# First self attention in two 64-row halves: even and odd heads on their own rows, maxima rows 22 apart

### Which function is being tuned?

```python
x_norm = modulate(_ln(x), shift_a, scale_a)
qkv = x_norm @ W_qkv + b_qkv
q, k, v = ...                                 # 16 heads of 8
attn_w = softmax(einsum('bhqd,bhkd->bhqk', q, k) * scale)
attn_out = einsum('bhqk,bhkd->bhqd', attn_w, v)
x = x + gate_a * (attn_out @ W_proj + b_proj)
# then cross attention and MLP; layer 1: windowed self attention, top-16 cross attention, SwiGLU;
# layer 2: self attention with rotary tables and a block mask, cross attention, MLP; layer 3: cross attention
```

### What was edited?

- Each pair of heads gets all 128 rows: the even head rows 0 to 63, the odd head rows 64 to 127. The six products of a head start at rows 3, 11, 25, 33, 47 and 55 of its half; the rows between them are free, and of these rows 0, 22 and 44 (and 66, 88, 110) carry the maxima, one transfer for a unit and half as before, with rows 22 apart.
- `QS` holds 8 pairs instead of 16 heads. The query copy is one plain copy; the key copy adds a bias that is 1 on the six maxima rows, which replaces GpSimd's memset.
- Maxima and scores multiply over 64 rows. An item is now four products of 128 columns. Items are ordered group 2n, group 2n+1 for each key tile; the first product of the even item goes out with it, the rest alternate even, odd. The even item is counted ready with its last product, behind the odd one's third.
- A value sum covers two groups of one key tile.
- `spread_out` holds 3,072 columns for queries and as many for keys; GpSimd zeroes the query part and makes four of the twelve identity copies, behind its first rstd; ScalarE makes five, VectorE three. Its products write 128 rows.
- SELF2's queries lie as pair, half of the columns for each parity; its products run over 128 rows.
- TAKEN, BANK_DIGITS, FILL_DIGITS and LOAD_LATER are new; LOAD_LATER has 10 entries, before 12.

```diff
-SPREAD_SLOTS = 25
-SPREAD_AT = {"k": (0, 4, 6), "q": (19, 9, 14)}
+STACK_ROWS = P // 2
+PRODUCT_AT = (3, 11, 25, 33, 47, 55)
+MAXIMA_STEP = 22
+MAXIMA_ROWS = slice(0, 5 * MAXIMA_STEP + 1, MAXIMA_STEP)
...
 def item_range(s):
-    return [(g, kt, j) for g in range(G) for kt in range(T if s == SELF0 else 1) for j in range(HG // HI[s])]
+    if s == SELF0:
+        return [(2 * n + odd, kt, 0) for n in range(G // 2) for kt in range(T) for odd in range(2)]
+    return [(g, 0, j) for g in range(G) for j in range(HG // HI[s])]
...
-LOAD_LATER = [0, 48, 114, 65, 50, 19, 10, 17, 11, 30, 72, 24]
+LOAD_LATER = [0, 4, 52, 49, 36, 12, 4, 20, 43, 8]
...
-        spread_out = sb("spread_out", [P, H2, SPREAD_SLOTS, 2 * D], BF16)
+        spread_out = sb("spread_out", [P, 2, H2, 3, 2, STACK_ROWS], BF16)
-        QS = sb("QS", [P, H, S], BF16)
+        QS = sb("QS", [P, H2, S], BF16)
-        mparts = sb("mparts", [P, NS, TH, 2, 3, H2], BF16)
+        mparts = sb("mparts", [P, NS, TH, 2, 2, 3, PAIRS_A_BANK], BF16)
...
-                    sp.dma_start(QS[QK_ROWS:ROWS, half * H2:(half + 1) * H2, b * SH:(b + 1) * SH], mT[:, b, half, :])\
+                    sp.dma_start(four(QS, half, slice(b * SH, (b + 1) * SH), MAXIMA_ROWS), mT[:, b, half, :])\
                       .then_inc(s_ms[b][half], 16)
...
-            pool.memset(KS[QK_ROWS:ROWS, :, :].bitcast(F32), TWO_ONES).then_inc(s_ones, 1)
-            pool.wait_ge(s_ones, 1)
+            pool.memset(spread_q.bitcast(F32), 0.0).then_inc(s_zeros_q, 1)
 
             def constants():
+                pool.wait_ge(s_ident, 16)
+                pool.wait_ge(s_zeros, 1)
+                pool.wait_ge(s_zeros_q, 1)
+                for i, part in ((1, 2), (0, 1), (0, 2)):
+                    set_spread(pool.tensor_copy, s_spread_rest, i, part)
...
-            for at in (12, 13, 19, 20, 21):
-                act.copy(spread_out[:, :, at, :], eye_by_pair).then_inc(s_spread_q, 1)
+            for part in (0, 1):
+                set_spread(act.copy, s_spread_k, 1, part)
...
-                    act.copy(KS[0:QK_ROWS, x[2], :], src[0:QK_ROWS, :]).then_inc(empty, 1)
+                    if x[2] == 0:
+                        act.wait_ge(s_ones, 1)
+                    act.activation(KS[:, x[2], :], src[:, :], ACT.Identity, bias=ones_rows_of_keys[:, :]).then_inc(empty, 1)
                 if x[0] == "qstack" and x[1] == BOTH:
-                    if x[2] == 0:
-                        act.wait_ge(s_odd, 1)
-                    for odd in range(2):
-                        ins = act.activation(QS[0:QK_ROWS, 2 * x[2] + odd, :], src[0:QK_ROWS, :], ACT.Identity,
-                                             scale=odd_rows[0:QK_ROWS, odd:odd + 1])
-                    ins.then_inc(empty, 1)
+                    act.copy(QS[:, x[2], :], src[:, :]).then_inc(empty, 1)
...
-            dve.memset(spread_all, 0.0).then_inc(s_zeros, 1)
+            dve.memset(spread_k, 0.0).then_inc(s_zeros, 1)
...
+                dve.tensor_reduce(ones_rows_of_keys[:, :], ident[:, MAXIMA_ROWS], AX, ALU.add).then_inc(s_ones, 1)
...
+                            pe.wait_ge(s_spread_rest, 4)
...
-                    ins = pe.matmul(to[:, :], QS[0:QK_ROWS, h, at:at + P], KS[0:QK_ROWS, h // 2, :],
+                    ins = pe.matmul(to[:, :], QS[rows_of(h % 2), h // 2, at:at + P], KS[rows_of(h % 2), h // 2, :],
                                     start=True, stop=True)
...
+                    odd = g % 2
+                    if not odd and kt == 0:
+                        pe.wait_ge(s_ms[b][g // 2], 16)
+
+                    def product(to, odd, i):
+                        pair, r = g // 2 * PAIRS_A_BANK + i, rows_of(odd)
+                        return pe.matmul(to[:, i * SH:(i + 1) * SH], KS[r, pair, kt * P:(kt + 1) * P],
+                                         QS[r, pair, b * SH:(b + 1) * SH], start=True, stop=True)
+
+                    if not odd:
+                        product(to, 0, 0)
+                        return
+                    even = bank(("ex", x[1], g - 1, kt, 0))
+                    for i in range(HI[s]):
+                        if i:
+                            ins = product(even, 0, i)
+                        if i == HI[s] - 1:
+                            ins.then_inc(scored.sem, 1)
+                        ins = product(to, 1, i)
```

More of the change, by code:

```diff
@@ L52, with rows_of_part, rows_of @@
 K_PART = [0, 1, 2, 0, 1, 0]
-SPREAD_SLOTS = 25
-SPREAD_AT = {"k": (0, 4, 6), "q": (19, 9, 14)}
[L57 to L60, removed]
+STACK_ROWS = P // 2
+PRODUCT_AT = (3, 11, 25, 33, 47, 55)
+MAXIMA_STEP = 22
+MAXIMA_ROWS = slice(0, 5 * MAXIMA_STEP + 1, MAXIMA_STEP)
+assert all(row % STACK_ROWS not in range(at, at + D) for row in range(P)[MAXIMA_ROWS] for at in PRODUCT_AT)
+assert [row // STACK_ROWS for row in range(P)[MAXIMA_ROWS]] == [0, 0, 0, 1, 1, 1]
+def rows_of_part(i, part):
+    return [at for at, of in zip(PRODUCT_AT, (Q_PART, K_PART)[i]) if of == part]
 H2 = H // 2
 PAIRS_A_BANK = 4
-QK_ROWS = 2 * len(Q_PART) * D
-ROWS = QK_ROWS + 3
+def rows_of(odd):
+    return slice(odd * STACK_ROWS, (odd + 1) * STACK_ROWS)
 GROUP_ROWS = P // G
@@ L427, with scores_ended_by @@
 TURNS = [x[1] for x in PE_ORDER if takes_output(x)]
+def scores_ended_by(x):
+    _, u, g, kt, j = x
+    if u[0] != SELF0:
+        return [x]
+    return [("ex", u, g - 1, kt, j), x] if g % 2 else []
+SCORED = [y for x in ITEMS for y in scores_ended_by(x)]
 MATCHES = [(x[1], x[2] - 1 if x[0] == "tk" else NBLOCKS[TOPK16] - 1) for x in DVE_ORDER
@@ L711, in spread, with set_spread, four @@
         def spread(i, part, pair):
[L713 to L723, removed]
+            return spread_out[:, i, pair, part].rearrange("p o r -> p (o r)")
+        spread_q, spread_k = [spread_out[:, i].rearrange("p h n o r -> p (h n o r)") for i in range(2)]
+        spread_all = spread_k
+        eye_by_pair = ident[:, :].rearrange("p (o d h) -> p h o d", o=2, h=H2)
+        def set_spread(copy, sem_, i, part):
+            for at in rows_of_part(i, part):
+                copy(spread_out[:, i, :, part, :, at:at + D], eye_by_pair).then_inc(sem_, 1)
+        def four(stack, n, to, rows_=slice(0, P)):
+            return stack[rows_, n * PAIRS_A_BANK:(n + 1) * PAIRS_A_BANK, to]
         def heads(ap):
@@ L1150, in do @@
                     (s, b), half = x[1:]
-                    heads_, n = slice(half * H2, (half + 1) * H2), TQ[s]
+                    heads_ = slice(half * H2, (half + 1) * H2)
                     maxima = maxima_of(x[1])
                     dve.wait_ge(emptied_by_vector.sem, emptied_by_vector[maxima[(half + 1) * len(maxima) // 2 - 1]])
-                    best, rest = mmax[:, b, 0:n, heads_], mres[:, b, 0:n, heads_]
-                    part = [mparts[:, b, 0:n, half, i, :] for i in range(3)]
+                    best, rest = [ap[:, b, 0, heads_].rearrange("p (j o) -> p o j", o=2) for ap in (mmax, mres)]
+                    part = [mparts[:, b, 0, half, :, i, :] for i in range(3)]
                     link(dve.tensor_scalar(part[0], best, -1.0, None, ALU.mult))
@@ L1413, in piece @@
                                 pe.wait_ge(done.sem, done[(key, BOTH)])
-                            ins = pe.matmul(to[0:QK_ROWS, :], spread(i, part, n),
+                            ins = pe.matmul(to[:, :], spread(i, part, n),
                                             parts[:, i, part, :, :].rearrange("p b q -> p (b q)"),
@@ L1421, in piece @@
                             for part in range(3):
-                                ins = pe.matmul(to[0:QK_ROWS, j * SH:(j + 1) * SH], spread(i, part, n * PAIRS_A_BANK + j),
+                                ins = pe.matmul(to[:, j * SH:(j + 1) * SH], spread(i, part, n * PAIRS_A_BANK + j),
                                                 parts[:, i, part, u[1], :], start=part == 0, stop=part == 2)
@@ L1598, in score @@
                 if s == SELF0:
-                    first = g * HG + j * HI[s]
-                    if first % H2 + kt == 0:
-                        pe.wait_ge(s_ms[b][first // H2], 16)
-                        pe.wait_ge(s_ones, 1)
-                    for pair in range(HI[s] // 2):
-                        h = first + 2 * pair
-                        at = slice(pair * 2 * SH, (pair + 1) * 2 * SH)
-                        ins = pe.matmul(to[:, at].rearrange("p (h q) -> p h q", h=2),
-                                        KS[0:ROWS, h // 2, kt * P:(kt + 1) * P],
-                                        QS[0:ROWS, h:h + 2, b * SH:(b + 1) * SH], start=True, stop=True)
+                    odd = g % 2
[15 more added lines that the diff above has]
+                        ins = product(to, 1, i)
                 else:
@@ L1648, in parts_of_items @@
                 def parts_of_items():
-                    for item in items:
-                        for i in range(HI[s]):
-                            yield item, item[4] * HI[s] + i
```

(13 more changed lines are left out.)

117 lines of the change are left out of this document (57 added, 60 removed).

### What did one profiled run look like?

One profiled execution on the slowest core, in us unless ns is written; L12 is line 12 of the kernel. 1 busy time (PEld: TensorE's weight loads), 2 busy tenths in 40 slices (PEclk: granted clock), 3 DMA queues, 4 the chain that ended last, 5 costly groups with the idle time before them and its releaser, 6 DMA issues.

```text
span 289.2 us, 8117 instructions; the slowest of 8 cores (286.7 to 289.2 us)
## 1 busy us (share of the span) xinstructions
PE 261.1 (90%) x2912; PEld 181.6 (63%) x2912; DVE 213.6 (74%) x867; ACT 199.3 (69%) x556; POOL 89.7 (31%) x140
## 2 busy tenths in 40 slices
PE   7789899999999999999988999866999999878775
PEld 3257575656757678786776776344779856634432
DVE  4959779978955346577999967999989989344341
ACT  5474846779899979979979864698563587506543
POOL 4100149410201544014547455747651000000100
PEclk9999979999999997999999879779999999999999
DMA  6999000000000000000000000000000000000000
GB/s 143 306 350 349 21 1 3 2 4 1 2 4 4 3 2 0 3 2 2 3 2 2 2 2 3 0 2 0 2 1 2 2 0 2 5 0 2 0 1 11
DMA packets 3032, 9.05 MB, mean 31 GB/s; under 512 B 739, under 2 KB 1968, under 8 KB 2608
## 3 DMA queue, kind: packets, MB, share of 16 engines
q1 hardware_dynamic: 2760, 8.48, 9.2%
q10 hardware_dynamic: 232, 0.05, 0.1%
HBM read 8.41 MB, written 0.07 MB: 29 GB/s over the span
## 4 chain that ended last, share of the span: by engine, by line
PE 61%; DVE 18%; ACT 12%; issue 6%; POOL 2%; DMA 1%; DVEq 0%; ACTq 0%
PE bank L1362 17%; PE outputs L1658 5%; PE bank L1378 4%; PE bank L1606 4%; PE bank L1475 4%; ACT PQ_others L1011 3%; PE outputs L1673 3%; PE bank L1500 3%; DVE mmax L1277 2%; ACT L894 2%; PE bank L1568 2%; PE bank L1414 2%; PE bank L1555 2%; ACT PT L912 2%; PE bank L1515 2%
## 5 line engine op out<-in xcount | busy, mean ns | idle before, releaser
L810 POOL TENSOR_TENSOR rstd<-veps,half_neg 128x1 f32<-128x1 f32 x27 | 15.2, 561 | 128.6 <-DVE veps L1079 128.5
L1277 DVE TENSOR_REDUCE mmax<-bank 128x1 f32<-128x512 f32 x64 | 40.6, 684 | 5.3 <-PE bank L1475 4.8
L910 ACT ACTIVATE PT<-bank 128x512 f32<-128x512 f32 x64 | 34.9, 602 | 9.1 <-PE bank L1606 8.7
L1011 ACT ACTIVATE PQ<-bank,shift 128x77 f32<-128x77 f32 (+2 forms) x96 | 28.7, 424 | 14.1 <-DVE shift L1284 11.9
L1011 ACT ACTIVATE PQ_others<-bank,shift 128x77 f32<-128x77 f32 (+1 forms) x144 | 33.3, 344 | 4.1 <-PE bank L1362 1.8
L1284 DVE TENSOR_REDUCE shift<-bank 128x4 f32<-128x308 f32 (+2 forms) x56 | 26.6, 514 | 8.1 <-PE bank L1515 4.9
L1169 DVE COPY PT<-bank 77x512 f32<-77x512 f32 (+2 forms) x32 | 21.4, 681 | 9.1 <-PE bank L1362 9.1
L1378 PE MATMUL bank<-spread_out 128*128 128x512 bf16 (+3 forms) x92 | 24.6, 357 | 2.8 <-ACT PQ_others L1011 2.0
L912 ACT ACTIVATE PT<-bank 77x512 f32<-77x512 f32 (+2 forms) x40 | 23.1, 606 | 4.3 <-PE bank L1362 3.5
L1362 PE MATMUL bank<-ident,PQ_others 128*77 128x128 f32 (+1 forms) x144 | 23.2, 302 | 2.7 <-ACT PQ_others L1011 2.6
L1606 PE MATMUL bank<-QS,KS 99*128 99x256 bf16 x128 | 20.5, 273 | 1.8 <-DVE ctxT L1335 1.3
(11 more groups left out here) (165 smaller groups left out, 596.5 us busy)
## 6 DMA issues: line engine op xcount, KB each, us to landing
W<-in_w SPq DMA_DIRECT2D x1, 1920.0 KB, 23.3
ada_then_heads<-in_ada SPq DMA_DIRECT2D x1, 1664.0 KB, 10.5
Wg<-in_raw SPq DMA_DIRECT2D x1, 1088.0 KB, 16.4
rows<-in_row SPq DMA_DIRECT2D x1, 896.0 KB, 13.7
context_then_hidden<-in_wc SPq DMA_DIRECT2D x1, 512.0 KB, 12.0
rope<-in_rope SPq DMA_DIRECT2D x1, 512.0 KB, 18.1
vrows<-in_vrow SPq DMA_DIRECT2D x1, 448.0 KB, 11.2
W<-in_w SPq DMA_DIRECT2D x1, 384.0 KB, 17.4
```

The costliest lines, as they stand in the source:

```text
L910: act.activation(to, frm, ACT.Exp, scale=SCALE).then_inc(ready_by_scalar.sem, 1)
L1011: ins = act.activation(unturned(b, n)[:, k], src[:, k], ACT.Exp, bias=shift[:, b, n % slots, i:i + 1], scale=1.0 if s == TOPK16 else -1.0)
L1277: dve.tensor_reduce(mmax[:, b, t, h:h + 1], src[:, :], AX, ALU.max).then_inc(empty, 1)
```

### What were the times without the change?

| | us |
|---|---|
| median of 3 runs | 292.03 |
| lowest, highest | 290.42, 310.76 |
| the profiled execution, its own time | 291.01 |
| its span on the slowest core (3) | 289.2 |
| spans of the eight cores | 286.7 to 289.2 |
| mean granted TensorE clock of the cores | 0.964 to 0.980 |

### Faster or slower?

Run time went down by 2.9%.

| | before | after |
|---|---|---|
| median, us | 292.1 (290.42 to 310.76, 4 runs) | 283.02 (281.08 to 284.68, 4 runs) |
| ratio after/before | | 0.9705, interval 0.9619 to 0.9792 |
| profiled execution, its time, us | 291.01 | 281.08 |
| its span on the slowest core, us | 289.2 | 279.3 |
| mean granted TensorE clock, by core | 0.964 to 0.980 | 0.981 to 0.994 |

A forecast was written before the change was run, and what follows sets the result against it. TensorE was taken to set the attention phase's pace. TensorE -3.0, ScalarE -0.6, table loads -1.1, second self attention -0.3 and fillers +0.6 summed to -4.4 us, from 291.0 to 286.6 us, range 280.5 to 295.

The forecast's parts named there:

- rival B: Row halves overlap well and half of ScalarE's 5.4 us saving counts: -9.5 us, 281.5 us; chance 0.28.
- Scores: First self attention: 256 score products at 36 ns each, two row halves overlapping, 9.2 us for 13.7: -4.5 us of TensorE.
- Maxima: Attention phase: 13 adjacent even and odd maxima products overlap, 0.2 us saved each: -2.6 us of TensorE, 0 without overlap.
- Changes of shape: Attention phase: 36 more switches between 64-row and full-array products at 0.1 us each: +3.6 us of TensorE.
- 0.85 of it reaches the end: TensorE's net -3.5 us in the attention phase shortens the kernel by 0.85 of that, -3.0 us.
- ScalarE: Before the scores: copies 5.4 us cheaper but beside VectorE's maxima, only the first counting: -0.6 us, up to -5.4 without cover.
- Table loads: ScalarE changes function tables 10 times instead of 12, 1.28 us a load: -1.1 us (0 to -2.6).
- Fillers: Behind 98.5 us: 4,480 more columns of warming products cost TensorE time: +0.6 us (0 to 1.9).
- Edits at nothing: Six side edits, including GpSimd's eye copies and pairwise-ready scores, costed at zero; exponentials' waits up by 3 us at worst.
- Rival C: Score halves don't overlap, as bank writes or loads serialise them: +2.5 us, 293.5 us; chance 0.15.
- D: The scores' weight loads stand bare, 103 ns a product: +10.2 us, 301.2 us; chance 0.07.
- E: VectorE's maxima and downstream stages absorb TensorE's 3.5 us, last score earlier with the same end: 290 us; chance 0.10.

The follow-up runs named there:

- one-half run: The changed kernel with every score and maximum product taken from rows 0 to 63, odd heads' own left out; ratio 1.0084, 295.5 us.
- two runs without overlap: Changed kernel with scores and maxima all from rows 0 to 63 (1.0084), and with them over all 128 rows, adding up both heads (0.9886).
- halves in turn: The changed kernel issuing a pair's four even score products, then its four odd ones, instead of alternating; ratio 0.9718, 283.35 us.
- two cores of the ruler: Kernel before on core 6 and changed kernel on core 0, clock 1.00 up to 89 us, compared by score times; spans 287.3 and 276.7 us.

### Why the prediction came out as it did

286.6 us was forecast, with 280.5 to 295.0 around it; 283.0 was measured, inside the range, and the gain is 9 us instead of 4.4: between the forecast and rival B. Faster by over 2% had been given 0.36, and no measurable change, which did not come, 0.57. By its steps:

- **Scores**, -4.5 us of TensorE: the mechanism held, the size was off. The term was mis-sized by taking 36 ns a product from the window scores; it is 27 ns (0.22 us for eight), below even the 29 ns of the lower bound, so 32 x 0.22 = 7.0 us and -6.7. The loads of 128 bf16 columns cost nothing that shows. The Trainium skill's 81 ns for a sustained stream (TensorE: Matmul & The Clock Gate, Back-to-back issue gap) is three times what this kernel's halves show, and its one-half run has 56.
- **Maxima**, -2.6 us: held; a pair takes 0.22 us. With the maxima alone over all rows the phase is 3.5 us longer, with 9 more changes of shape in it (97 for 88), some 0.8 us.
- **Changes of shape**, +3.6 x 0.85 = +3.1 us: the price held, 0.09 us for each between the two runs without overlap. From before to after the records show 88 for 54 in the phase, 34 more where the forecast had 36. Ahead of the scores they were not costed: 16 for 2. By the Trainium skill's page TensorEngine Tiling (Key Properties) a change of tiling mode drains the engine; the trace agrees, 0.22 us against 0.33 behind the sums.
- **0.85 of it reaches the end**: in keeping with the cleanest pair of runs. On one half TensorE has 32 x 0.23 = 7.4 us more for the scores and 2.3 to 2.8 for 11 to 13 pairs of maxima, 9.7 to 10.2 in all, and the phase is 8.1 to 8.8 us longer, 0.8 to 0.9 of it. From before to after, -6.7 - 2.6 + 3.1 = -6.2 stands against a phase 6.3 us shorter, but ScalarE's relief and the new order are in that number too.
- **ScalarE**, -0.6 us: the step that failed. It was argued that VectorE's maxima cover the copies. It costs 2.4 us to put the eight copies back. So the cover was only partial: the first score comes later by some 0.4 to 1.2 us, and the phase, which was to be TensorE's throughout, is 1.4 us longer. What the argument left out, as far as the traces tell, are the last copies, which stand close ahead of the first exponentials, and that ScalarE becomes the bound later in the phase. The bound of -5.4 was given, and rival B took half of it.
- **Table loads**, -1.1 us: 0.9 measured. **Second self attention**, -0.3: not priced alone, behind the last score nothing of the kind shows between the layouts (187.2 and 187.0).
- **Fillers**, +0.6 us: no step saw what they are for here. They were costed as time and not as clock. The kernel after was granted 0.99 behind the phase on all cores of its profile, 0.94 to 0.99 when measured again, and before 0.93 to 0.97. At 0.94 a core under the new tables needs 189.4 to 189.6 us behind the last score (the runs with the halves in turn, core 0, and with the queries copied twice), at 0.99 187.1: some 2.4 us. Some 1 to 2 us of the median's gain are clock, by this estimate. It is not chance: over 46 executions of before no core had a mean clock above 0.986, and over ten of the old layout with the new tables 30 of 80 cores had 0.99 or more. So the higher clock comes with the tables; whether by the order, the fillers or the table loads, stays open.
- **Edits at nothing**: GpSimd's four eye copies took 0.41 us each and ended at 8.7 us on core 5, its first stack product starts at 12.6. The waits of the exponentials on the scores fell from 8.7 us to 4.3, rather than rising by 3:

```profile
ACT PT L935 <- PE bank L1630: 4.3, 9, 1.2
```

The expectation that the last stack copy ends before 32 us missed: it starts at 37.8 on core 5, as the new order has it there. Rival C and D (no overlap, bare loads) are refuted by the 27 ns, E by the last score and the end moving together. Added up on the two cores of the ruler, 287.3 - 276.7 = 10.6 us from before to after: 7.0 up to the last score (6.6 layout, 0.4 tables), 0.9 table loads, and the rest, 2.7, put to the clock. That the gain is 4.7 us over the forecast is, by an estimate from these terms, 1.9 for the scores (2.2 x 0.85), 1.8 for ScalarE and about 1 for the clock.

### What carries over to other kernels?

If products contract over 64 rows, place the operands of independent ones on different row halves, and their results in different banks, as here (one bank was not tried): two such products took the time of one, even in runs of four of one half and four of the other, at a price of 0.09 us for each change between this shape and another. Count those changes in the order of the work before choosing. When an engine that holds a phase is relieved, look at once for the next one: copies that were hidden are then worth their time. Compare cores at equal clock, milestone by milestone, and look over all cores how well each stretch repeats: the phase here did to 0.1 us in most kernels and the stretch behind it to 0.2, the start of the phase only to some 0.5, while the slowest core's span mixes in the clock.

### What was not expected of the hardware?

- Eight 64-row products of 128 columns with a weight load each take 0.22 us, 27 ns each, in alternation or half by half; on one half they take 0.45.
- Warming products of 40,704 columns are worth 8 us in the changed kernel, and the 36,224 of before 11 us; without them the clock was 0.90 and 0.89.
- Placing maxima, a transfer of 24 runs, held the chain for 1.92 us in the kernel before (at 58.31 us) and for 2.98 us in the run on one half. TensorE had other work meanwhile and stood idle for it only 0.3 and 0.5 us:

```profile
57.46 2.98 DMA QS<-mT
```
